# Two-layer decoder with mLSTM and MoE on 8 cores: the end of an mLSTM group moves from VectorE to three engines, with eight hidden buffers, a 3:1 split of key masks, and a new order of steps

## The chip, the cores and the metric

One Trainium2 chip. The program runs on all 8 of its cores at once, every core takes 16 of the 128 sequences, and no core waits for another. The metric is device time in microseconds (us) of the slowest core, from launch to the last store; the median of several executions is compared. All arithmetic is fp32, except three bf16 helpers (filler matmuls, causal masks, the expert selector).

## The reference, cut to what matters

The input is x (128 sequences, 64 tokens, 128 features) and a context of the same shape. Six residual parts follow one another:

```python
x = x + linear_attention(layernorm(x))                 # "la": 16 heads, rope, relu
x = x + mlstm(q=layernorm(x), k=ctx, v=ctx)            # "ml": 8 heads, causal gates
x = x + moe(layernorm(x))                              # "r0" router top 2 of 8, "se" SiLU experts + shared
y = layernorm(x); x = x + y + softmax_attention(affine_layernorm(y))   # "at", causal, 16 heads, rope
x = x + softmax_attention(layernorm(x), ctx, ctx)      # "at", cross
x = x + moe(layernorm(x))                              # "r1" router top 2 of 20, "le" linear experts
```

The part that the change rewrites is the end of the mLSTM cell, where h is the output of the cell over all heads:

```python
mu = h.mean(axis=-1, keepdims=True)
var = h.var(axis=-1, keepdims=True)
return (h - mu) / jnp.sqrt(var + LN_EPS) * ln_scale
```

## The kernel before, in words

A core holds its 1024 tokens as 8 tiles of 128 partitions, and works on them in 4 groups j = 0 to 3 of two tiles (TG = 2, 256 tokens). x stays in SBUF from the first load to the last store. Each of the seven stages (la, ml, r0, se, at, r1, le) is a function that returns one routine for each engine; a group passes through the stages in order, and several groups are in different stages at once.

What sets the order on each engine is the table STEPS (lines 28 to 248): for each stage, engine and step it holds a tick for each group. Every engine walks over the ticks and issues what is due at each, so the table is the full order of the instructions of TensorE ("pe"), ScalarE ("act"), VectorE ("dve") and GpSimd ("pool"). Between the engines only semaphores count. An engine that waits holds up all that is queued behind it. The last part, "zeros", says how many filler matmuls (line 295, on a tile of zeros, results never read) TensorE issues ahead of a step; they are there to keep it busy while it would wait.

The places of the change:

- **The end of an mLSTM group.** VectorE computes h of a group and its mean and variance (step "last", lines 834 to 861). ScalarE turns the variance into 1/sqrt with Ln and Exp (line 744, in the helper at lines 353 and 357); for the last group GpSimd does it (lines 368 and 373). Then, in step "add", VectorE runs four scalar_tensor_tensor instructions of 128x128: (h - mean) * ln_scale for both tiles (line 866), and hn * rstd + x for both (line 870). The result x is read by the router r0: VectorE takes its statistics, ScalarE its roots, GpSimd normalises it (line 1029), TensorE turns it (line 960), ScalarE copies it (line 991), and then the experts' first matmuls can use it.
- **The hidden buffers of the experts.** se runs 8 units for each group: TensorE computes the two halves of a unit (line 1175), ScalarE takes the SiLU (line 1154), VectorE multiplies them into hid[unit number % HB] (line 1230, HB = 4); for 6 of 8 units VectorE also multiplies by the routing weight (line 1237), and TensorE multiplies by the second weights (line 1208). Line 1228 makes VectorE wait until the buffer's unit of HB units ago was read.
- **The key masks of the attentions.** For each of 8 groups of "at" (4 causal, 4 cross) the keys are multiplied by 4 member masks: two by GpSimd (line 1336) and two by ScalarE (line 1411). The scores on TensorE (line 1459) wait for both.

Other names that are spoken of: the mLSTM scores are lines 758 to 771 (the last two read argL and argR, which GpSimd makes from VectorE's scans, lines 668 and 671), ml_q_tok is ScalarE's normalisation of the mLSTM query (line 729, two instructions of the same form as the new ones), ml_ln_shift (line 386) is GpSimd's small -mean * rstd for it. The first score group to follow them is scaled by ml_dE (line 709) and ml_cT (line 857).

## Time and profile before

| what | us |
|---|---|
| median of three runs | 247.35 (247.24 to 248.4) |
| the profiled execution: its time | 247.07 |
| its span on the slowest core (core 2) | 245.0 |
| spans of the 8 cores | 242.6 to 245.0 |
| TensorE busy (2199 matmuls) | 228.6, 93% |
| VectorE busy | 187.9, 77% |
| ScalarE busy | 155.1, 63% |
| GpSimd busy | 76.4, 31% |

The span runs from the first to the last instruction of one core; 2.07 us of the profiled execution's time lie outside it. "Busy" of TensorE holds the filler matmuls as well. The profile's chain of work that ended last gives 60% of the span to TensorE, 16% to VectorE, 12% to ScalarE, 7% to issue and 1% to GpSimd.

### The profile page before, as it was taken

The numbers are of one execution on the slowest core, as the hardware profiler recorded it, in microseconds if no ns is written. First come the engines' busy times: TensorE is split into PE (matmuls) and PEld (weight loads), VectorE is DVE, ScalarE is ACT, GpSimd is POOL, SyncE is SP. The second block draws the span as 40 slices with busy tenths as digits, with TensorE's granted clock in tenths as the row PEclk, the third lists the DMA queues.
The fourth block names the chain that finished last, engine by engine and source line by source line (L and its number), as shares of the span: only waits on it lengthen the run. The fifth ranks groups of instructions, "written<-read, shape, count | busy, mean of one in ns | idle before, by whom it ended". The sixth has DMA issues, their size and how long they took to land.

```text
span 245.0 us, 6137 instructions; the slowest of 8 cores (242.6 to 245.0 us)
## 1 busy us (share of the span) xinstructions
PE 228.6 (93%) x2199; PEld 157.4 (64%) x2199; DVE 187.9 (77%) x592; ACT 155.1 (63%) x404; POOL 76.4 (31%) x139
## 2 busy tenths in 40 slices
PE   8699988889999999999899998978999999999995
PEld 2356766666778777886676877856766734444455
DVE  2649879888968867588998887588767498999952
ACT  2336856543735633347889787789988783877630
POOL 8364455462140012150450413203100004262700
PEclk9889999999999999999999998999999999999999
DMA  6999300000000000000000000000000000000000
GB/s 157 303 328 329 116 0 4 3 3 1 3 0 0 3 1 1 0 0 3 0 3 4 0 4 3 0 3 3 0 3 5 0 0 3 0 0 23 21 24 21
DMA packets 2189, 8.41 MB, mean 34 GB/s; under 512 B 240, under 2 KB 1264, under 8 KB 1776
## 3 DMA queue, kind: packets, MB, share of 16 engines
q1 hardware_dynamic: 1872, 7.36, 9.4%
q10 hardware_dynamic: 288, 0.66, 1.1%
q8 instruction: 18, 0.29, 0.5%
q14 instruction: 11, 0.09, 0.1%
HBM read 7.50 MB, written 0.52 MB: 33 GB/s over the span
## 4 chain that ended last, share of the span: by engine, by line
PE 60%; DVE 16%; ACT 12%; issue 7%; DMA 2%; POOL 1%; SPq 0%; DVEq 0%; ACTq 0%; POOLq 0%
PE psum L1686 14%; PE psum L1175 6%; PE psum L1511 5%; PE psum L1434 4%; PE psum L1208 4%; PE psum L454 2%; DMA x<-in_x 2%; PE psum L1711 2%; ACT at_pT L1388 2%; ACT at_vB L1361 2%; PE psum L1527 2%; PE psum L1459 1%; DVE at_nm L1573 1%; PE psum L1491 1%; DVE se_hid L1230 1%
## 5 line engine op out<-in xcount | busy, mean ns | idle before, releaser
L1686 PE MATMUL psum<-pack_last,r_xT 128*128 128x512 f32 x80 | 37.3, 598 | 0.1
L1175 PE MATMUL psum<-r_xT,pack_late 128*128 128x256 f32 x120 | 30.4, 385 | 0.7 <-DVE se_hid L1230 0.5
L1573 DVE TENSOR_REDUCE at_nm<-psum 128x8 f32<-128x512 f32 x32 | 21.8, 682 | 7.2 <-PE psum L1459 7.0
L1730 DVE SCALAR_TENSOR_TENSOR le_acc<-psum,r_rw,le_acc 128x128 f32<-128x128 f32 x88 | 23.7, 343 | 2.6 <-issue 1.9
L1175 PEld LDWEIGHTS psum<-r_xT,pack_late 128*128 128x128 f32 x120 | 21.5, 190 | 5.4 <-DVE se_hid L1230 2.4
L1652 ACT ACTIVATE le_prod<-psum,r_rw 128x128 f32<-128x128 f32 x64 | 17.2, 373 | 11.4 <-PE psum L1686 11.4
L1577 DVE TENSOR_TENSOR at_prob<-psum,at_nm 128x512 f32<-128x512 f32 x32 | 22.1, 692 | 1.1
L1434 PE MATMUL psum<-pack_first,at_prob 128*128 128x128 f32 x128 | 20.7, 286 | 2.4 <-ACT at_pT L1388 2.0
L1686 PEld LDWEIGHTS psum<-pack_last,r_xT 128*128 128x128 f32 x80 | 13.9, 190 | 13.6 <-issue 11.3
L1388 ACT ACTIVATE at_pT<-psum 128x512 f32<-128x512 f32 x32 | 18.9, 592 | 4.8 <-PE psum L1434 4.4
L1383 ACT ACTIVATE at_prob<-at_prob 128x512 f32<-128x512 f32 x32 | 19.3, 627 | 1.6 <-DVE at_prob L1577 1.4
L1154 ACT ACTIVATE se_act_g<-psum 128x256 f32<-128x256 f32 x28 | 10.4, 381 | 14.3 <-PE psum L1175 8.2
L1434 PEld LDWEIGHTS psum<-pack_first,at_prob 128*128 128x128 f32 x128 | 14.7, 144 | 6.5 <-issue 4.2
L1511 PEld LDWEIGHTS psum<-at_vB,at_pT 128*64 128x64 f32 x512 | 16.1, 139 | 3.8 <-issue 2.8
L1511 PE MATMUL psum<-at_vB,at_pT 128*64 128x18 f32 x512 | 17.4, 213 | 0.0
L295 PE MATMUL psum<-idle_zeros 128*128 128x512 bf16 x49 | 15.5, 419 | 1.0 <-POOL idle_zeros L288 1.0
L1230 DVE TENSOR_TENSOR se_hid<-psum,se_act_g 128x256 f32<-128x256 f32 (+1 forms) x32 | 12.8, 417 | 4.1 <-ACT se_act_g L1154 1.8
L308 ACT ACT_TABLE_LOAD x11 | 14.1, 1283 | 1.8 <-POOL ln_eps L1861 1.6
L1336 POOL TENSOR_TENSOR at_km<-at_ra,pack_late 128x256 f32<-128x256 f32 x16 | 9.5, 612 | 17.2 <-ACT at_ra L1377 16.9
L1341 POOL TENSOR_TENSOR at_ra<-at_ra,at_rb 128x256 f32<-128x256 f32 x8 | 5.7, 730 | 25.8 <-DVE at_rb L1541 25.8
L1208 PE MATMUL psum<-se_hw,pack_late 128*128 128x256 f32 x48 | 13.4, 385 | 0.0
L1237 DVE TENSOR_TENSOR se_hw<-psum,se_hid 128x256 f32<-128x256 f32 x24 | 9.7, 419 | 4.0 <-PE psum L1196 3.3
(227 smaller groups left out, 488.4 us busy)
## 6 DMA issues: line engine op xcount, KB each, us to landing
pack_late<-in_late SPq DMA_DIRECT2D x1, 2796.0 KB, 18.9
pack_last<-in_last SPq DMA_DIRECT2D x1, 1420.5 KB, 24.5
ctx_rows<-in_ctx_rows SPq DMA_DIRECT2D x1, 1024.0 KB, 10.3
x<-in_x SPq DMA_DIRECT2D x4, 128.0 KB, 6.3
ctx_tokens<-in_ctx SPq DMA_DIRECT2D x1, 512.0 KB, 19.7
out<-x SPq DMA_DIRECT2D x4, 128.0 KB, 1.7
pack_mid<-in_mid SPq DMA_DIRECT2D x1, 409.0 KB, 7.3
pack_early<-in_early ACTq DMA_DIRECT2D x1, 392.0 KB, 6.5
```

Of the source, the lines that this page charges most:

```text
L295: pe.matmul(bank.ap, self.zeros[:, :], self.zeros[:, :].unsqueeze(1).to_broadcast([P, bank.ap.shape[-1] // P, P]), start=True, stop=True)
L1175: mm = pe.matmul(bank.ap[:, TOK * half:TOK * half + TOK], w1[:, half, unit, :], xT[:, TOK * k:TOK * k + TOK], start=True, stop=True)
L1208: mm = pe.matmul(out_ps, w2[:, unit, :], by_unit, start=(unit == 0), stop=(unit == UNITS - 1))
L1383: act.activation(p, p, ACT.Exp, scale=SCALE).then_inc(exp_done, 1)
L1388: act.activation(pT[:, k % 2, half, :], pT_b.ap, ACT.Copy).then_inc(pT_done, 1)
L1434: mm = pe.transpose(pT_b.ap[:, P * c:P * c + P], prob[:, k % 2, gr, P * pr:P * pr + P], g.ident[:, :])
L1511: mm = pe.matmul(o_ps[q, k % PPG, 2 * VW * n:2 * VW * n + 2 * VW], pT[:, k % 2, half, P * c + SEQ * i:P * c + SEQ * i + SEQ], vB[:, j % VB ...
L1573: dve.tensor_reduce(nm[:, k % 2, gs, :], scores(half), AX.X, ALU.max).then_inc(nm_done, 1)
L1577: dve.tensor_tensor(prob[:, k % 2, gs, :].rearrange("p g (m k) -> p g m k", m=M), scores(half), nm[:, k % 2, gs, :].unsqueeze(3).to_broadc ...
L1652: op = act.activation(prod[:, j % 2, q, i, d], act_bank(n, q).ap[:, d], ACT.Copy, scale=rw[:, TG * j + q, C * c + e:C * c + e + 1])
L1686: pe.matmul(bank.ap, xT[:, P * m:P * m + P], we[:, c, :], start=True, stop=True).then_inc(ready, 1)
L1730: dve.scalar_tensor_tensor(out=acc[:, j % 2, q, :], in0=dve_bank(n, q).ap[:, D * e:D * e + D], scalar=rw[:, TG * j + q, C * c + e:C * c + ...
```

## The change

Four things change.

1. The end of an mLSTM group. GpSimd now computes -mean * rstd for both tiles (two 128x1 instructions, step "last_shifts"), ScalarE computes h * rstd + shift (two 128x128 ACTIVATE Identity, step "last_norm"), GpSimd multiplies both tiles by ln_scale (one 128x256 tensor_tensor, step "weigh"), and VectorE adds them to x (one 128x256 tensor_tensor). hn gets two buffers.
2. HB goes from 4 to 8. Unit 7 uses only half of the partitions of its buffer, which is now always the same one, so GpSimd clears the other half once.
3. Of the four key masks GpSimd does three and ScalarE one.
4. Every step gets a new tick, and the fillers new places (56 in all instead of 49).

```diff
-    hn = g.sb("ml_hn", [P, TG, D])
-    ln, ln_h = LayerNorm(g, "ml_ln", g.tiles, by_act=True), LayerNorm(g, "ml_lnh", TG, by_pool=[N - 1])
+    hn = g.sb("ml_hn", [P, 2, TG, D])
+    ln, ln_h = LayerNorm(g, "ml_ln", g.tiles, by_act=True), LayerNorm(g, "ml_lnh", g.tiles, by_pool=[N - 1], by_act=True)
...
+        for j in due(on_pool["last_shifts"], t):
+            ln_h.shifts(pool, TG * j, j)
+        for j in due(on_pool["weigh"], t):
+            pool.wait_ge(h_normed, TG * j + TG)
+            pool.tensor_tensor(hn[:, j % 2, :, :], hn[:, j % 2, :, :], lns[:, :].unsqueeze(1).to_broadcast([P, TG, D]),
+                               ALU.mult).then_inc(hn_done, 1)
...
+        for j in due(on_act["last_norm"], t):
+            act.wait_ge(ln_h.shifted, TG * j + TG)
+            if j >= 2:
+                act.wait_ge(x_new, j - 1)
+            for k in range(TG):
+                n = TG * j + k
+                act.activation(hn[:, j % 2, k, :], h[:, j % 2, k, :], ACT.Identity, bias=ln_h.shift[:, n:n + 1],
+                               scale=ln_h.scale(n)).then_inc(h_normed, 1)
...
         for j in due(on_dve["add"], t):
-            u = j % 2
-            ln_h.wait_roots(dve, j)
-            for k in range(TG):
-                dve.scalar_tensor_tensor(out=hn[:, k, :], in0=h[:, u, k, :], scalar=ln_h.mean(k), in1=lns[:, :],
-                                         op0=ALU.subtract, op1=ALU.mult).then_inc(hn_done, 1)
-            for k in range(TG):
-                dve.wait_ge(hn_done, TG * j + k + 1)
-                op = dve.scalar_tensor_tensor(out=g.x[:, TG * j + k, :], in0=hn[:, k, :], scalar=ln_h.scale(k),
-                                              in1=g.x[:, TG * j + k, :], op0=ALU.mult, op1=ALU.add)
-            op.then_inc(x_new, 1)
+            rows = g.x[:, TG * j:TG * j + TG, :]
+            dve.wait_ge(hn_done, j + 1)
+            dve.tensor_tensor(rows, rows, hn[:, j % 2, :, :], ALU.add).then_inc(x_new, 1)
...
-    HB = 4
+    HB = 8
...
+        pool.memset(hid[HALF:P, UNITS - 1, :], 0.0).then_inc(cleared, 1)
+        pool.wait_ge(cleared, 3)
...
-            for m in range(M // 2, M):
+            for m in range(1, M):
...
-            for m in range(M // 2):
-                op = act.activation(km[:, j % 2, :, m, :], by_row(ra[:, j % 2, 1, :]), ACT.Copy, scale=m_member[:, m:m + 1])
-            op.then_inc(km_done, 1)
+            act.activation(km[:, j % 2, :, 0, :], by_row(ra[:, j % 2, 1, :]), ACT.Copy, scale=m_member[:, 0:1]).then_inc(km_done, 1)
...
-        "ml_values": (0, 0, 0, 0, 2, 1, 0, 2),
-        "ml_floor": (0, 3, 1, 2),
-        "r0_turn": (0, 4, 0, 0),
+        "ml_values": (0, 0, 1, 0, 0, 5, 0, 0),
+        "ml_floor": (0, 0, 6, 0),
+        "r0_turn": (0, 4, 6, 0),
```

What the table moves is read best in the order of the instructions. The first place is TensorE at the end of the mLSTM, from the scores of the last group on. Before (line 295 is a filler, 960 the turn of the router's input, 983 the router's logits, 798 and 787 the end of the mLSTM, 1175 the experts' first matmuls):

```order
L771 MATMUL psum<-ml_argR,pack_mid 128x256 x4
L295 MATMUL psum<-idle_zeros 128x512 x4
L960 MATMUL psum<-pack_first,r_xn 128x128 x2
L295 MATMUL psum<-idle_zeros 128x512 x3
L983 MATMUL psum<-pack_mid,r_xT 128x8 x4
L295 MATMUL psum<-idle_zeros 128x512 x2
L798 MATMUL psum<-pack_first,ml_floor 64x8 x4
L787 MATMUL psum<-ml_vB,ml_cT 64x34 x8
L295 MATMUL psum<-idle_zeros 128x512 x2
L787 MATMUL psum<-ml_vB,ml_cT 64x34 x8
L960 MATMUL psum<-pack_first,r_xn 128x128 x2
L1175 MATMUL psum<-r_xT,pack_late 128x256 x6
```

Now (the same lines are 298, 970, 993, 815, 804 and 1187):

```order
L788 MATMUL psum<-ml_argR,pack_mid 128x256 x4
L298 MATMUL psum<-idle_zeros 128x512 x4
L970 MATMUL psum<-pack_first,r_xn 128x128 x2
L993 MATMUL psum<-pack_mid,r_xT 128x8 x4
L804 MATMUL psum<-ml_vB,ml_cT 64x34 x16
L815 MATMUL psum<-pack_first,ml_floor 64x8 x4
L1187 MATMUL psum<-r_xT,pack_late 128x256 x2
L298 MATMUL psum<-idle_zeros 128x512 x6
L970 MATMUL psum<-pack_first,r_xn 128x128 x2
L1187 MATMUL psum<-r_xT,pack_late 128x256 x6
L1195 MATMUL psum<-pack_first,r_rw 8x128 x2
L1187 MATMUL psum<-r_xT,pack_late 128x256 x11
```

One unit of the experts (the row 128x256 x2) now stands ahead of the third group's turn, six fillers stand between them, and the fillers ahead of the logits and the values are gone.

The second place is GpSimd from the third mLSTM group to the router's third norm. Before (1029 is the router's norm, 668 and 671 make argL and argR, 681 the masked keys):

```order
L668 TENSOR_TENSOR ml_argL<-ml_gg,pack_mid 128x128
L671 TENSOR_TENSOR ml_argR<-ml_cm,pack_mid 128x256
L681 TENSOR_TENSOR ml_kE<-ml_kT,pack_mid 128x4x64 x2
L1029 TENSOR_SCALAR r_xn<-x,r_ln_mv,r_ln_rstd 128x128 x4
L668 TENSOR_TENSOR ml_argL<-ml_gg,pack_mid 128x128
L671 TENSOR_TENSOR ml_argR<-ml_cm,pack_mid 128x256
L1029 TENSOR_SCALAR r_xn<-x,r_ln_mv,r_ln_rstd 128x128 x2
```

Now (1039, 677, 680 and 690; 671 is the new multiplication by ln_scale, 389 with ml_lnh_shift the new shifts):

```order
L680 TENSOR_TENSOR ml_argR<-ml_cm,pack_mid 128x256
L389 TENSOR_SCALAR ml_ln_shift<-ml_ln_mv,ml_ln_rstd 128x1 x2
L690 TENSOR_TENSOR ml_kE<-ml_kT,pack_mid 128x4x64 x2
L389 TENSOR_SCALAR ml_lnh_shift<-ml_lnh_mv,ml_lnh_rstd 128x1 x2
L671 TENSOR_TENSOR ml_hn<-ml_hn,pack_mid 128x256
L1039 TENSOR_SCALAR r_xn<-x,r_ln_mv,r_ln_rstd 128x128 x2
L677 TENSOR_TENSOR ml_argL<-ml_gg,pack_mid 128x128
L680 TENSOR_TENSOR ml_argR<-ml_cm,pack_mid 128x256
L1039 TENSOR_SCALAR r_xn<-x,r_ln_mv,r_ln_rstd 128x128 x2
L701 COPY ml_vB<-ctx_rows 64x16x16 x2
L389 TENSOR_SCALAR ml_lnh_shift<-ml_lnh_mv,ml_lnh_rstd 128x1 x2
L671 TENSOR_TENSOR ml_hn<-ml_hn,pack_mid 128x256
```

The norm of the router's group 1 stood ahead of the last argL and argR and now stands behind them; two new steps for each group stand in the same queue.

## Rows read from the trace of the kernel before

**Rows 1.** Cores: span of each and its mean granted clock.

```profile
core 1: 244.4 us, clock 0.993
core 2: 245.0 us, clock 0.986
```

**Rows 2.** Windows, core 2: us; busy PE, PEld, DVE, ACT, POOL; clock, DMA share, GB/s.

```profile
11.10:61.10 50.00, 46.34 (x668) 31.96 (x669) 39.87 (x140) 27.15 (x80) 26.44 (x47) 0.97 0.31 103
61.10:111.10 50.00, 49.16 (x259) 39.32 (x264) 37.60 (x131) 24.91 (x60) 10.39 (x18) 1.00 0.00 1
111.10:180.00 68.90, 64.01 (x891) 48.94 (x891) 57.12 (x128) 57.52 (x140) 17.34 (x28) 0.98 0.01 2
180.00:205.00 25.00, 24.01 (x227) 14.41 (x225) 17.05 (x60) 21.49 (x53) 2.42 (x5) 1.00 0.01 1
```

**Rows 3.** The first of these windows, of the filler matmuls of line 295 alone.

```profile
11.10:61.10 50.00, 6.77 (x22) 1.92 (x22) 0.97 0.31 103
```

**Rows 4.** Timeline of VectorE: start, duration, instructions; ends of groups 0 and 2.

```profile
40.92 0.58 DVE L866 SCALAR_TENSOR_TENSOR ml_hn<-ml_h,ml_lnh_mv,pack_mid 128x128 f32<-128x128 f32 x2
...
41.95 1.22 DVE L857 TENSOR_TENSOR ml_cT<-psum,ml_dE 128x1024 f32<-128x1024 f32 x1
...
51.51 0.28 DVE L896 SCALAR_TENSOR_TENSOR ml_gg<-psum,pack_mid,ml_cs 128x64 f32<-128x64 f32 x1
...
55.64 0.61 DVE L870 SCALAR_TENSOR_TENSOR x<-ml_hn,ml_lnh_rstd,x 128x128 f32<-128x128 f32 x2
```

**Rows 5.** Groups by line: count, busy us, mean ns of one, idle before.

```profile
L1411 ACT ACTIVATE at_km<-at_ra,pack_late 128x256 f32<-128x256 f32 x16 | 7.2, 502 | 0.8 <-POOL at_ra L1341 0.7
...
L1336 POOL TENSOR_TENSOR at_km<-at_ra,pack_late 128x256 f32<-128x256 f32 x16 | 9.5, 612 | 17.2 <-ACT at_ra L1377 16.9
...
L729 ACT ACTIVATE ml_q_tok<-x,ml_ln_shift,ml_ln_rstd 128x128 f32<-128x128 f32 x8 | 3.5, 484 | 0.7 <-POOL ml_ln_shift L386 0.6
...
L386 POOL TENSOR_SCALAR ml_ln_shift<-ml_ln_mv,ml_ln_rstd 128x1 f32<-128x1 f32 x8 | 2.0, 265 | 6.9 <-ACT ml_ln_rstd L357 6.8
```

**Rows 6.** Timeline of GpSimd: router norms of groups 1 and 2.

```profile
52.53 1.57 POOL L1029 TENSOR_SCALAR r_xn<-x,r_ln_mv,r_ln_rstd 128x128 f32<-128x128 f32 x2 [1.43 <-PE psum L960]
54.06 0.40 POOL L668 TENSOR_TENSOR ml_argL<-ml_gg,pack_mid 128x128 f32<-128x128 f32 x1
...
57.99 1.57 POOL L1029 TENSOR_SCALAR r_xn<-x,r_ln_mv,r_ln_rstd 128x128 f32<-128x128 f32 x2 [2.96 <-ACT r_ln_rstd L357]
```

**Rows 7.** Timeline of TensorE: end of the mLSTM, first units of the experts.

```profile
55.09 0.71 PE L771 MATMUL psum<-ml_argR,pack_mid 32*128 32x256 f32 x8
55.73 1.04 PE L295 MATMUL psum<-idle_zeros 128*128 128x512 bf16 x4
...
57.51 1.03 PE L983 MATMUL psum<-pack_mid,r_xT 128*128 128x8 f32 x8
...
60.87 0.44 PE L960 MATMUL psum<-pack_first,r_xn 128*128 128x128 f32 x2
61.14 2.76 PE L1175 MATMUL psum<-r_xT,pack_late 128*128 128x256 f32 x12
```

**Rows 8.** Timeline of VectorE: first and last of seven router instructions, batch 0.

```profile
58.58 0.19 DVE L1073 COPY r_lg<-psum 128x32 f32<-128x32 f32 x1 [0.43 <-PE psum L983]
...
59.87 0.19 DVE L1078 SCALAR_TENSOR_TENSOR r_rest<-r_pick,r_lg 128x32 f32<-128x32 f32 x1
```

**Rows 9.** Window 150 to 154 us: core 1 first, then core 2.

```profile
150.00:154.00 4.00, 3.32 (x52) 2.73 (x45) 3.90 (x10) 3.14 (x8) 0.72 (x1) 1.00 0.01 4
...
150.00:154.00 4.00, 3.35 (x16) 3.09 (x16) 3.25 (x7) 1.90 (x4) 0.72 (x1) 0.61 0.02 4
```

**Rows 10.** Timeline of VectorE: one instruction of line 845, twice.

```profile
37.68 0.49 DVE L845 TENSOR_SCALAR ml_den<-ml_den 128x16 f32<-128x16 f32 x1
...
45.45 0.17 DVE L845 TENSOR_SCALAR ml_den<-ml_den 128x16 f32<-128x16 f32 x1
```

**Rows 11.** Timeline of GpSimd at the first of these.

```profile
37.52 0.62 POOL L671 TENSOR_TENSOR ml_argR<-ml_cm,pack_mid 128x256 f32<-128x256 f32 x1
```

More of the change, by code:

```diff
@@ L95 @@
         "pe": {
-            "turn": (48, 50, 55, 72),
-            "logits": (51, 79),
+            "turn": (48, 50, 56, 67),
+            "logits": (51, 70),
         },
         "act": {
-            "copy": (56, 59, 63, 76),
-            "exp": (61, 82),
-            "roots": (53, 55, 60, -1),
+            "copy": (58, 62, 68, 80),
+            "exp": (65, 85),
+            "roots": (56, 59, 66, -1),
         },
         "pool": {
-            "norm": (26, 27, 29, 32),
-            "powers": (-1, -1, -1, 31),
-            "setup": (17,),
+            "norm": (29, 31, 35, 40),
+            "powers": (-1, -1, -1, 39),
+            "setup": (14,),
         },
         "dve": {
-            "weights": (46, 75),
-            "stats": (35, 38, 42, 55),
-            "best": (44, 68),
-            "second": (45, 70),
+            "weights": (48, 72),
+            "stats": (35, 39, 44, 53),
+            "best": (42, 62),
+            "second": (46, 69),
         },
@@ L117 @@
         "pe": {
-            "turn": (264, 271, 279, 293),
-            "logits": (277, 283, 299),
-            "hidden": (275, 281, 295),
+            "turn": (267, 271, 279, 293),
+            "logits": (277, 282, 300),
+            "hidden": (274, 280, 295),
         },
         "act": {
-            "copy": (216, 225, 229, 240),
-            "exp": (230, 239, 244),
-            "roots": (205, 219, 227, 236),
-            "gelu": (226, 231, 242),
-            "norm": (206, 220, 228, 237),
+            "copy": (223, 227, 234, 243),
+            "exp": (233, 242, 249),
+            "roots": (209, 219, 231, 240),
+            "gelu": (230, 235, 246),
+            "norm": (217, 225, 232, 241),
         },
         "pool": {
-            "norm": (55, 56, 57, 59),
+            "norm": (63, 64, 65, 68),
             "powers": (-1, -1, -1, -1),
@@ L134 @@
             "weights": (198, 209, 216),
[L135 to L137 removed]
+            "stats": (184, 189, 194, 206),
+            "best": (196, 201, 213),
+            "second": (197, 208, 215),
         },
@@ new lines @@
+            "scores": (156, 162, 171, 178, 187, 193, 202, 212, 218, 225, 231, 238, 243, 248, 254, 263),
+            "values": (173, 183, 196, 197, 205, 214, 223, 227, 236, 242, 249, 255, 260, 265, 273, 276),
+            "rows": (136, 155, 172, 181, 208, 220, 234, 245),
+            "v": (148, 165, 180, 203, 215, 229, 240, 257),
+            "qk": (140, 157, 174, 189, 213, 226, 237, 247),
+            "weigh": (195, 207, 217, 230, 250, 258, 272, 283),
+            "final": (201, 210, 221, 233, 252, 262, 275, 290),
@@ L184 @@
-            "turn": (120, 123, 129, 130, 133, 137, 139, 143, 147, 149, 152, 157, 160, 165, 168, 169, 174, 177, 183, 186, 192, 194, 197, 200, 204, 207, 210, 212, 215, 218, 221, 224),
-            "rows": (105, 111, 126, 136, 158, 170, 182, 193),
-            "masks": (114, 122, 134, 145, 163, 176, 188, 198),
-            "roots": (-1, -1, 116, 125, 150, 159, 173, 189),
-            "base": (94, 110, 127, 144, -1, -1, -1, -1),
+            "final": (151, 158, 167, 183, 205, 214, 229, 237),
+            "values": (118, 126, 136, 157, 168, 182, 197, 213),
@@ new lines @@
+            "qk": (-1, -1, -1, -1, 162, 177, 190, 202),
+            "exp": (120, 122, 130, 131, 134, 137, 140, 144, 145, 147, 148, 152, 163, 164, 169, 171, 172, 174, 180, 187, 188, 193, 194, 195, 200, 203, 208, 210, 211, 216, 221, 224),
+            "turn": (124, 127, 133, 135, 138, 141, 143, 146, 149, 153, 156, 160, 166, 170, 173, 176, 181, 184, 186, 192, 196, 198, 201, 206, 207, 212, 215, 218, 220, 222, 226, 228),
+            "rows": (111, 119, 129, 142, 159, 175, 185, 199),
+            "masks": (115, 123, 139, 150, 165, 178, 191, 204),
@@ L207 @@
+            "rotate_rest": (118, 131, 141, 148, -1, -1, -1, -1),
+            "norm": (86, 114, 135, 140, 155, 162, 170, 177),
+            "stats": (81, 110, 127, 136, 153, 158, 166, 174),
         },
```

206 lines of the change are left out of this document (98 added, 108 removed).

## The prediction

> **What bounds the kernel now.** I read the cores first: core 2 is the longest, core 1 only 0.6 us shorter [rows 1]. The profiled execution took 247.07 us, 245.0 of them on core 2 and 2.07 outside its span; it is 0.28 below the median of 247.35, and I sum against 247.07. A difference of 0.5% (1.24 us) is about what a measurement of this kernel can tell from no change.
>
> Then the windows by stage [rows 2]. TensorE is the busiest engine in all four, but not in the same way. In the experts' stretch (61.1 to 111.1) it works 49.16 of 50.00 us: nothing but 0.84 us can be gained there. In the first 50 us it shows 46.34, and 6.77 of these are 22 filler matmuls [rows 3], so 50.00 - 46.34 + 6.77 = 10.4 us are waits, covered or open, on the other engines. In the attention (111.1 to 180) it works 64.01 of 68.90 us, with ScalarE at 57.52 and VectorE at 57.12 (83% each); then 24.01 of 25.00. TensorE's real work is the same after the change, so time can only come out of its waits: at most 10.4 us of mLSTM, 0.8 of experts, and 4.9 of attention.
>
> **The change part by part.**
>
> **A, the end of an mLSTM group.** VectorE sheds four 128x128 instructions. In group 0 they run from 40.92 to 41.95, 1.03 us [rows 4]. The addition of one 128x256 tensor that replaces them has no row of its own; half of the four is 0.5, and I take 0.45, so VectorE gains about 0.6 us a group, 2.3 in all. ScalarE gets two Identity instructions of the form of ml_q_tok, 484 ns each, 0.97 a group, 3.9 in all; GpSimd gets two shifts of 265 ns and a 128x256 tensor_tensor of 612 ns (both forms have a row), 1.14 a group, 4.6 in all [rows 5]. Neither is full, but the path from h to x was VectorE alone behind its roots, and now passes through GpSimd, ScalarE, GpSimd and VectorE.
>
> What the new order gives: GpSimd made argL of the last group at 54.06, though its input gg was ready at 51.79 (51.51 + 0.28) [rows 4], because the router's norm of group 1 stood ahead of it and itself waited 1.43 us for TensorE [rows 6]. That norm now stands behind it. This removes up to 2.3 us (54.06 - 51.79) before the last scores. What the new order takes: ScalarE's new pair of group 1 (0.97) stands in ScalarE's queue where the gates of the last group are prepared, and by the order of TensorE shown above 4 fillers stay behind the last scores while 6 come ahead of the third router turn. I take the end of the last scores as unchanged, 55.80 (55.09 + 0.71) [rows 7].
>
> From there to the router's third turn, step by step. Four fillers 1.04 and a turn 0.27 (the first turn's start to the next row, 61.14 - 60.87), 57.1; ScalarE's copy of it 0.4, 57.5, an estimate below its 0.48 for a norm. ScalarE's pair for group 2, 0.97, 58.5; GpSimd's weighing 0.61, 59.1. VectorE is by then in the seven router instructions of a batch, which took 58.58 to 60.06 (59.87 + 0.19) [rows 8] behind logits that ended at 58.54 (57.51 + 1.03) [rows 7]; they start about the same time, so the addition runs from 60.0 to 60.45. In the kernel before x was there at 56.25 (55.64 + 0.61) [rows 4] and the norm began at 57.99 [rows 6], 1.74 later; the norm takes 1.57 and the turn 0.27. So 60.45 + 1.74 + 1.57 + 0.27 = 64.0, where TensorE began the experts' first run of units at 61.14. One unit (12 matmuls are three units, 2.76, so 0.92) now stands ahead of that turn and is worked meanwhile. That leaves 64.0 - 61.14 - 0.92 = 1.9 us later; since VectorE's saving of 0.6 us in groups 0 and 1 lies ahead of this, I take **+1.7**. Bounds: -2.3, if the freed argL comes through whole and VectorE meets the addition before the seven; +3.0, if the addition and the norm's roots each also meet a queue of one more instruction of 0.6.
>
> **B, eight hidden buffers.** VectorE waits only for the unit before the last seven. In the experts' window all that TensorE can gain is its 0.84 us of idle time [rows 2]; with one or two fillers behind it, at most 1.2. I take **-1.0** (0 to -1.2): with the units ahead, VectorE may also work off the stretch that A delays. The extra clearing on GpSimd lies in its idle time before the first norm, so 0, and if that cover were gone it would be one instruction of some 0.2 to 0.6.
>
> **C, the key masks.** ScalarE sheds one of its two mask instructions for each of 8 groups, 502 ns each, 4.0 us, in the stretch where it is busy 83%; GpSimd gets 8 of 612 ns, 4.9 us, where it is busy 17.34 of 68.90 [rows 2, 5]. The masks of a group now take three in a row, 1.84, instead of 1.22 beside ScalarE's 1.00: if the scores wait for them it costs 0.6 a group, but TensorE has the weighing and turns of other groups to do. VectorE stays as full as it was, and it is the other 83%, so a shed ScalarE gives back less than its 4.0. I take **-1.5**: a third of the 4.0, rounded up for the new order. Bounds: +1.0 (two late masks) and -3.2 (eight times the 0.4 that ScalarE gives net).
>
> **D, the clock.** In 150 to 154 us core 2 was granted 0.61 on average, a part of it at the lower level of 1.2 GHz, and core 1 had 1.00 [rows 9]. Still core 1 is only 0.6 us shorter [rows 1]: the dip was mostly absorbed. It came where TensorE had little to do between the parts; a new order may move it. I take **-0.4** (0 to -0.6).
>
> Sum: +1.7 - 1.0 - 1.5 - 0.4 = -1.2, so 247.07 - 1.2 = **245.9 us**, 1.45 below the median, 0.6%.
>
> **The rivals.**
>
> **Even.** The additions to ScalarE and GpSimd and the reliefs are off the path: the attention gives only half (C -0.7), A costs what B gives and 0.7 more. 247.07 + 0.7 - 0.7 = 247.1. For it speaks that TensorE sits at 93% and its real work is untouched; against it the 4.9 us of idle time beside an 83% ScalarE.
>
> **Slower: TensorE waits at the third router turn.** The one mechanism is the longer path of A. h of group 2 must pass four engines, each with its own queue, and every unit of the experts for groups 2 and 3 comes behind it. TensorE has one unit and 6 fillers to bridge it. The experts' stretch has no slack that could give it back (49.16 of 50.00), so the whole +1.7 stays unless the attention gives as much. With B at 0, C and D at -0.1 together: 247.07 + 1.7 - 0.1 = 248.7. It decides as soon as B, C and D together give less than 1.7. For it speaks that VectorE was the only engine in that path and the change saves it only 0.6 there; against it the order of TensorE above, which puts a unit ahead.
>
> **Slower: VectorE and GpSimd collide.** The same instruction of line 845 took 0.49 us at 37.68 and 0.17 at 45.45 [rows 10]; in the first case GpSimd's argR ran from 37.52 to 38.14 [rows 11], which covers it, so such a meeting costs VectorE 0.32. The change puts 20 more long instructions on GpSimd (4 weighings, 8 masks, 8 shifts), most of them beside a busy VectorE: 20 x 0.32 = 6.4 at the most, with half of it on the path and the relief taken off, +2: 249.1. Against it: the 16 instructions that VectorE sheds met GpSimd too.
> The Trainium skill, page "SBUF — State Buffer", section "Who interferes with whom", says the same of the mechanism: VectorE and GpSimd share a port pair as an exclusive lock, a VectorE instruction that reads two operands from SBUF contends with GpSimd's reads, and the loser waits for the whole instruction of the other. By that rule each new mask that is met could cost VectorE up to the mask's whole time; the pair of rows above agrees in kind, and shows it (0.32 us) for an instruction with a single tensor input too.
>
> **The change not doing what it says.** The two masks might simply never be a limit, and B might not let VectorE run ahead. Both are inside "even".
>
> **How the numbers follow.** My forecast 0.55: within the spread of its terms 0.42 falls below 246.1 and 0.13 between. Even 0.17. Slower at the turn 0.22, collisions 0.06. Faster by over 0.5% (below 246.1): 0.42. Within 0.5%: 0.13 + 0.17 = 0.30. Slower by over 0.5% (above 248.6): 0.22 + 0.06 = 0.28. The range: downwards the bounds with A at 0 give 247.07 - 1.2 - 2.3 - 0.4 = 243.2, C at 2.3 between its bound and my value; A at its best bound besides I leave out, one in ten. Upwards 249.2 holds the turn and the collisions, with one in ten beyond. Range 243.2 to 249.2; the forecast's own is 244.5 to 247.0.
>
> **What the profile after would show.** A right: line 671 of GpSimd at about 0.6, two Identity of some 0.48 on ScalarE, argL of the last group no longer behind a router norm, and the first long run of the experts beginning near 64, less one unit. Wrong: TensorE waiting over 1 us ahead of it, or none. B right: the window of the experts busy over 49.5 of 50, and no wait on the buffer. C right: ScalarE about 53.5 busy in the attention, the stretch from the end of the experts to the last product shorter by 1.5; wrong: scores that wait for GpSimd's masks. D right: no core below 1.00 around 150. Collisions: line 845 or the additions at double their time with GpSimd beside them. The prediction as a whole is wrong if the first experts come later than 65, or if the attention is as long as before.

## The result, and the profile after

The changed kernel takes **251.11 us** (median of 4, 250.52 to 251.62) against 247.3 us of the kernel before in the same comparison: ratio **1.0126, 95% interval 1.0071 to 1.0182**, slower by about 3.1 us by the ratio (the medians alone differ by 3.8). I had forecast 245.9 and a range that ended at 249.2.

The cores first, those of the changed kernel (compare [rows 1]):

```profile
core 2: 246.7 us, clock 1.000
...
core 7: 249.4 us, clock 0.986
```

The slowest core is 4.4 us longer than the slowest before, but it is an exception: the median core went from 244.15 to 247.4 (+3.2). Core 7 is 2.7 us longer than core 2, and it had lost all of it by 41 us. Here are TensorE's last four matmuls of the linear attention (line 484 before, 487 now) and VectorE's last addition of the program (line 1737 before, 1749 now), on core 7 before, then on core 2 and core 7 of the changed kernel:

```profile
38.05 0.71 PE L484 MATMUL psum<-pack_early,la_atT 128*128 128x128 f32 x4
...
240.00 0.42 DVE L1737 TENSOR_TENSOR x<-psum,le_acc 128x256 f32<-128x256 f32 x1 [2.57 <-PE psum L1711]
...
38.43 0.61 PE L487 MATMUL psum<-pack_early,la_atT 128*128 128x128 f32 x4
...
244.12 0.42 DVE L1749 TENSOR_TENSOR x<-psum,le_acc 128x256 f32<-128x256 f32 x1 [2.57 <-PE psum L1723]
...
41.10 0.61 PE L487 MATMUL psum<-pack_early,la_atT 128*128 128x128 f32 x4
...
246.83 0.42 DVE L1749 TENSOR_TENSOR x<-psum,le_acc 128x256 f32<-128x256 f32 x1 [2.58 <-PE psum L1723]
```

A part of the 2.7 us is the clock: core 7 shows 0.66 in the window 13 to 18 us, where core 2 shows 1.00. It shows a low clock once more in the window 60 to 65 us (core 2, then core 7: us; busy PE, PEld, DVE, ACT, POOL; granted clock, DMA share, GB/s), but that fall cost it nothing that shows at the end:

```profile
60.00:65.00 5.00, 3.63 (x19) 2.56 (x17) 4.34 (x22) 3.63 (x8) 3.09 (x6) 1.00 0.02 5
...
60.00:65.00 5.00, 5.00 (x51) 3.33 (x51) 4.37 (x23) 2.37 (x6) 1.99 (x3) 0.66 0.02 5
```

The start of these four matmuls serves as a **mark** for all that follows. I call the time from the mark to the start of that addition the **rest** of a core. In the changed kernel it is 205.6 to 205.7 us on every core. In the kernel before it is 201.9 to 202.1 on the four cores whose clock held all that time, and 203.4 to 203.5 on the other four, whose clock fell at about 150 us. So the changed kernel works 3.7 us longer where the clock holds. The median core shows less of it, because half of the cores before had paid 1.5 us to the clock.

To find where the time is, I take core 7 before (242.6 us) and core 2 after (246.7), which both had clock 1.00 up to 230 us, and merge the intervals of TensorE's timeline without the filler matmuls: what is left of each stretch is time without a matmul of the computation in flight.

| stretch, us | before | after | change |
|---|---|---|---|
| 0 to 30, linear attention | 10.25 | 10.81 | +0.6 |
| 30 to 50, mLSTM | 4.13 | 3.89 | -0.2 |
| 50 to 66, its end, third router turn | 3.40 | 4.97 | +1.6 |
| 66 to 110, experts | 0.45 | 0.35 | -0.1 |
| 110 to 190, attention | 6.58 | 6.18 | -0.4 |
| 190 to 230 | 0.75 | 1.23 | +0.5 |
| 230 to 240, last stage | 0.11 | 1.94 | +1.8 |

They add up to 3.7 of the 4.1 us between these two cores. The first entry is regained by the end of the last mLSTM scores, which is 54.76 on the one core and 54.75 on the other. Of the two large entries, the one at 50 to 66 us is where I had a term; the largest is where I had none.

**The third router turn.** TensorE's timeline of the changed kernel, core 2 (start, us, instructions, idle time before and what ended it; compare [rows 7]):

```profile
54.14 0.61 PE L788 MATMUL psum<-ml_argR,pack_mid 32*128 32x256 f32 x8
54.68 1.04 PE L298 MATMUL psum<-idle_zeros 128*128 128x512 bf16 x4
...
58.68 1.13 PE L1187 MATMUL psum<-r_xT,pack_late 128*128 128x256 f32 x4
59.65 1.46 PE L298 MATMUL psum<-idle_zeros 128*128 128x512 bf16 x6
62.48 0.44 PE L970 MATMUL psum<-pack_first,r_xn 128*128 128x128 f32 x2 [1.37 <-POOL r_xn L1039]
62.75 2.75 PE L1187 MATMUL psum<-r_xT,pack_late 128*128 128x256 f32 x12
```

The six fillers end and TensorE still waits 1.37 us for GpSimd's norm of group 2. What that norm waited for, in VectorE's, ScalarE's and GpSimd's timelines:

```profile
56.25 0.87 ACT L758 ACTIVATE ml_hn<-ml_h,ml_lnh_shift,ml_lnh_rstd 128x128 f32<-128x128 f32 x2
...
57.20 0.64 POOL L671 TENSOR_TENSOR ml_hn<-ml_hn,pack_mid 128x256 f32<-128x256 f32 x1 [1.08 <-ACT ml_hn L758]
60.84 1.58 POOL L1039 TENSOR_SCALAR r_xn<-x,r_ln_mv,r_ln_rstd 128x128 f32<-128x128 f32 x2 [3.00 <-ACT r_ln_rstd L360]
...
57.52 0.19 DVE L1083 COPY r_lg<-psum 128x32 f32<-128x32 f32 x1 [0.42 <-PE psum L993]
...
59.01 0.42 DVE L882 TENSOR_TENSOR x<-x,ml_hn 128x256 f32<-128x256 f32 x1
```

The weighing ends at 57.84, but VectorE is in the router's seven instructions until 58.97; the addition follows at 59.01. This is the chain of the prediction, nearly link for link: from the end of the last scores to the long run of units it forecast 8.2 us (55.80 to 64.0), and 54.75 to 62.75 are 8.0. The freed argL was made 1.8 us earlier than before (51.20 against 53.03), and the last scores ended no earlier.

**The last stage.** TensorE, core 2 after:

```profile
228.76 1.88 PE L1698 MATMUL psum<-pack_last,r_xT 128*128 128x512 f32 x4
232.58 0.38 PE L1704 MATMUL psum<-pack_first,r_rw 128*20 128x128 f32 x2 [1.94 <-DVE x L1749]
```

It waits 1.94 us for an addition of VectorE. VectorE ahead of it, then GpSimd in the same time (the router's instructions 128x40, and GpSimd's folds of the products):

```profile
227.51 1.11 DVE L1070 SCALAR_TENSOR_TENSOR r_pick<-r_pre,r_eq 128x40 f32<-128x40 f32 x1
228.66 0.77 DVE L1094 TENSOR_TENSOR r_pick<-r_pick 128x40 f32<-128x40 f32 x1
229.46 0.20 DVE L1058 TENSOR_REDUCE r_den<-r_ex 128x2 f32<-128x40 f32 x1
229.69 0.17 DVE L1059 RECIPROCAL r_den<-r_den 128x2 f32<-128x2 f32 x1
229.88 1.29 DVE L1060 TENSOR_TENSOR r_pick<-r_pick,r_ex 128x40 f32<-128x40 f32 x1
231.21 0.77 DVE L1061 TENSOR_TENSOR r_rw<-r_pick,r_den 128x40 f32<-128x40 f32 x1
232.01 0.42 DVE L1749 TENSOR_TENSOR x<-psum,le_acc 128x256 f32<-128x256 f32 x1
```

```profile
227.29 1.28 POOL L1675 TENSOR_TENSOR le_prod<-le_prod 128x512 f32<-128x512 f32 x1 [4.54 <-ACT le_prod L1664]
228.64 0.72 POOL L1677 TENSOR_TENSOR le_prod<-le_prod 128x256 f32<-128x256 f32 x1
229.44 0.46 POOL L1679 TENSOR_TENSOR le_prod<-le_prod 128x128 f32<-128x128 f32 x1
229.86 1.26 POOL L1675 TENSOR_TENSOR le_prod<-le_prod 128x512 f32<-128x512 f32 x1
231.20 0.72 POOL L1677 TENSOR_TENSOR le_prod<-le_prod 128x256 f32<-128x256 f32 x1
```

Laid side by side, four small VectorE instructions that read two tensors (lines 1070, 1094, 1060 and 1061) each end 0.05 to 0.07 us after the fold that they meet (228.62 and 228.57, 229.43 and 229.36, 231.17 and 231.12, 231.98 and 231.92), where 0.20 is what each takes alone. The four cost 3.94 instead of 0.8 us. The two between them, which read one tensor, ran beside the third fold at 0.20 and 0.17. The folds stood there before as well. What the new table moved is the router. Before, sixteen of VectorE's products (line 1730) followed the second pass of the last batch. Core 7 before, VectorE, then GpSimd:

```profile
221.89 0.20 DVE L1060 SCALAR_TENSOR_TENSOR r_pick<-r_pre,r_eq 128x40 f32<-128x40 f32 x1
...
222.36 4.23 DVE L1730 SCALAR_TENSOR_TENSOR le_acc<-psum,r_rw,le_acc 128x128 f32<-128x128 f32 x16
```

```profile
224.85 1.27 POOL L1663 TENSOR_TENSOR le_prod<-le_prod 128x512 f32<-128x512 f32 x1 [4.83 <-ACT le_prod L1652]
```

Now all sixteen precede it, eight ahead of the first pass and eight between the two, and the second pass lies under the folds. The Trainium skill, page "SBUF — State Buffer", section "Who interferes with whom", says that the engine that comes second waits for the whole instruction of the other; these four pairs agree, as in each the fold had begun first.

### The profile page after: what moved, and what is told of

Read it like the earlier page. It is cut to its first block, busy times and chain, and to the rows that moved or that the text cites. A ratio compares the mean times of both kernels' runs of the same rounds, so it can differ in the third digit from the quotient of the medians.

```text
span 249.4 us, 6164 instructions; the slowest of 8 cores (246.7 to 249.4 us)
## 1 busy us (share of the span) xinstructions
PE 231.9 (93%) x2206; PEld 157.8 (63%) x2206; DVE 186.1 (75%) x580; ACT 155.2 (62%) x404; POOL 85.7 (34%) x160
## 4 chain that ended last, share of the span: by engine, by line
PE 66%; DVE 15%; ACT 8%; issue 6%; DMA 3%; SPq 0%; DVEq 0%; ACTq 0%
PE psum L1187 11%; PE psum L1698 8%; PE psum L1222 6%; PE psum L1446 4%; PE psum L1523 3%; DVE le_acc L1742 3%; DMA x<-in_x 3%; PE psum L298 3%; PE psum L1471 3%; ACT at_vB L1375 2%; PE psum L1723 2%; PE psum L457 2%; DVE at_nm L1585 2%; PE psum L1503 2%; ACT at_pT L1402 2%
## 5 line engine op out<-in xcount | busy, mean ns | idle before, releaser
L1698 PE MATMUL psum<-pack_last,r_xT 128*128 128x512 f32 x80 | 36.7, 597 | 0.3 <-DVE le_acc L1742 0.3
L1187 PEld LDWEIGHTS psum<-r_xT,pack_late 128*128 128x128 f32 x120 | 22.2, 194 | 3.5 <-DVE se_hid L1244 0.7
L1350 POOL TENSOR_TENSOR at_km<-at_ra,pack_late 128x256 f32<-128x256 f32 x24 | 14.0, 614 | 23.9 <-ACT at_ra L1391 23.6
L1446 PE MATMUL psum<-pack_first,at_prob 128*128 128x128 f32 x128 | 20.1, 280 | 2.1 <-ACT at_pT L1402 1.6
L298 PE MATMUL psum<-idle_zeros 128*128 128x512 bf16 x56 | 18.5, 457 | 2.8 <-ACT la_vo L546 1.8
L1446 PEld LDWEIGHTS psum<-pack_first,at_prob 128*128 128x128 f32 x128 | 13.9, 141 | 8.0 <-issue 6.9
L1222 PE MATMUL psum<-se_hw,pack_late 128*128 128x256 f32 x48 | 14.0, 390 | 0.2 <-DVE se_hw L1251 0.2
L1675 POOL TENSOR_TENSOR le_prod<-le_prod 128x512 f32<-128x512 f32 x6 | 7.6, 1270 | 17.7 <-ACT le_prod L1664 17.7
L298 PEld LDWEIGHTS psum<-idle_zeros 128*128 128x128 bf16 x56 | 6.1, 115 | 11.1 <-issue 5.7
## 6 DMA issues: line engine op xcount, KB each, us to landing
ctx_rows<-in_ctx_rows SPq DMA_DIRECT2D x1, 1024.0 KB, 11.5
```

Source lines behind the costliest of these rows:

```text
L298: pe.matmul(bank.ap, self.zeros[:, :], self.zeros[:, :].unsqueeze(1).to_broadcast([P, bank.ap.shape[-1] // P, P]), start=True, stop=True)
L1187: mm = pe.matmul(bank.ap[:, TOK * half:TOK * half + TOK], w1[:, half, unit, :], xT[:, TOK * k:TOK * k + TOK], start=True, stop=True)
L1222: mm = pe.matmul(out_ps, w2[:, unit, :], by_unit, start=(unit == 0), stop=(unit == UNITS - 1))
L1446: mm = pe.transpose(pT_b.ap[:, P * c:P * c + P], prob[:, k % 2, gr, P * pr:P * pr + P], g.ident[:, :])
L1698: pe.matmul(bank.ap, xT[:, P * m:P * m + P], we[:, c, :], start=True, stop=True).then_inc(ready, 1)
```

## The experiments

A ratio is to the kernel before on the same chip, with its 95% interval. "Median span" is that of the 8 cores of one profiled execution: 244.15 before, 247.4 after. "Rest" is the length defined above, on cores whose clock held in it if nothing else is said: 201.9 to 202.1 before, 205.7 after.

**The order of the last router batch.** One swap in VectorE's table of the changed kernel ("second" of the router r1, "products" of the linear experts):

```diff
-            "second": (197, 208, 215),
+            "second": (197, 208, 214),
...
-            "products": (199, 200, 202, 203, 204, 207, 211, 212, 214, 218, 219, 221),
+            "products": (199, 200, 202, 203, 204, 207, 211, 212, 215, 218, 219, 221),
```

> The changed kernel with one swap in VectorE's order: the second pass of the last router batch goes ahead of the eight products that now precede it, as in the kernel before. Theory: the 1.94 us for which TensorE waits at 230.6 in the changed kernel comes from that pass meeting GpSimd's two sets of folds, so the wait shrinks to under 0.3 us and the time falls by 1.7 to 2.0 us, to about 249.2, ratio to the kernel before about 1.007. Rival, that the wait comes from everything being 2 us late there (the folds move along with the products): the wait stays above 1.5 us and the time at 251.

Ratio 0.9993 (0.9959 to 1.0026), median span 245.3. The second pass takes 0.20 an instruction again, and TensorE has no idle time in the stretch:

```profile
230.00:240.00 10.00, 10.00 (x43) 5.48 (x42) 7.29 (x26) 4.75 (x18) 2.80 (x4) 1.00 0.09 28
```

The swap takes 2.1 us from the median span and from the rest (203.6), more than the 1.7 to 2.0 expected, and leaves no measurable difference to the kernel before. The weights, which come after the products, still meet the folds there (0.39 and 0.77 us on core 2), and TensorE does not wait for them.

The folds made small, with the order left:

```diff
-            pool.tensor_tensor(p[:, 0, :], p[:, 0, :], p[:, 1, :], ALU.add)
+            pool.tensor_tensor(p[:, 0, 0:1], p[:, 0, 0:1], p[:, 1, 0:1], ALU.add)
```

(and the same for the other two of each set.)

> The changed kernel with all its folds of GpSimd on one column instead of 512, 256 and 128 (so most of the sum over the experts' products is left out; the instructions, their order and their semaphores stay). Theory of the collision: the four router instructions that took 1.11, 0.77, 1.29 and 0.77 us fall to about 0.2 each, TensorE's wait of 1.94 us to about 0, and the span by 1.5 to 2.0 us. Rival, that the order alone makes VectorE late: the wait stays above 1.2 us, since only VectorE's own queue counts.

The first of the four, at the same place in the same order, and the addition:

```profile
227.50 0.20 DVE L1070 SCALAR_TENSOR_TENSOR r_pick<-r_pre,r_eq 128x40 f32<-128x40 f32 x1
...
229.05 0.42 DVE L1749 TENSOR_TENSOR x<-psum,le_acc 128x256 f32<-128x256 f32 x1 [0.21 <-PE psum L1723]
```

The wait is gone, median span 245.0 (one execution, 249.16; the longest core is 247.3). So it is the meeting, not the length of VectorE's queue. The reverse, the new order in the kernel before (products 7 and 8 at 212 and 214, passes of batch 2 at 213 and 215):

> The kernel before with the changed kernel's order of VectorE in the last router batch alone (two products ahead of the first pass, one between the passes). Theory: the second pass and the weights meet GpSimd's folds, TensorE waits 1.5 to 2.0 us for VectorE's addition near 229, and the time rises by as much, ratio 1.006 to 1.008. Rival, that the changed kernel's tail is late only with the other steps of its order: under 0.5 us, ratio within 1.002.

TensorE waits 2.06 us for the addition (core 1), median span 245.75 (+1.6), rest 204.2 (+2.2), ratio 1.0165 (1.0114 to 1.0217), above what I expected; three cores of this profile (mean clock 0.966 to 0.986) also spent stretches at the lower level, and two of them fell to it in 230 to 240 us, behind this wait.

**The end of an mLSTM group.** The old four instructions of VectorE back in the changed kernel:

```diff
-            dve.wait_ge(hn_done, j + 1)
-            dve.tensor_tensor(rows, rows, hn[:, j % 2, :, :], ALU.add).then_inc(x_new, 1)
+            ln_h.wait_roots(dve, j)
...
+                dve.scalar_tensor_tensor(out=hn[:, u, k, :], in0=h[:, u, k, :], scalar=ln_h.mean(TG * j + k), in1=lns[:, :],
+                                         op0=ALU.subtract, op1=ALU.mult).then_inc(hn_done, 1)
```

(For group 2 the addition and the statistics also move ahead of cT, and the roots ahead of the last floor.)

> The changed kernel with the old end of an mLSTM group: VectorE's four instructions of 128x128, no work of ScalarE and GpSimd for it; for group 2 the addition and the statistics stand ahead of cT as before, and ScalarE's roots of that group ahead of the last floor. Theory: TensorE's wait of 1.37 us at the third router turn goes and the experts' long run begins 1.2 to 2.0 us earlier; the tail is as late as before, so the time is 249.3 to 249.9, ratio 1.008 to 1.011. Rival, that the new order of everything else holds the turn: it begins within 0.4 us of 62.5 and the time stays at 251.

Neither the expected gain nor the rival. The norm of group 2 was ready at 59.97 on core 5, the six fillers stand in its way, and TensorE waits 0.68 for cT, which now stands behind the four. Counted from the mark the long run begins 0.8 us earlier than in the changed kernel (23.5 instead of 24.3), and the rest is 205.5 on the two cores whose clock held: 0.1 to 0.2 shorter. The time is longer all the same, ratio 1.0164 (1.0110 to 1.0217). Six of 8 cores have a clock of 0.50 to 0.76 in 60 to 65 us, where the changed kernel had two, and their rests are 207.1 to 208.7.

The new end, with its addition ahead of the router's seven:

> The changed kernel with its new end of an mLSTM group, but for group 2 VectorE's addition and statistics ahead of the router's seven instructions, and ScalarE's roots ahead of the last floor. If it is the place in VectorE's queue that costs, the third turn begins 1.0 us earlier (61.5 instead of 62.5) and the time falls by 0.5 to 1.0; if it is the length of the chain through ScalarE and GpSimd (weighing ends at 57.84), the turn moves by under 0.4 us, and the router's weights come later instead.

The turn comes at 63.42 on core 7, whose mark is at 39.54: 23.9 us behind it, against 24.1 in the changed kernel. So the place of the addition was not what held the turn. The router's copy of its logits (line 1083) now waits for the addition, and TensorE 1.18 us for that copy. The rest is 206.0 on the two cores whose clock held, 0.3 longer; six cores fell to a lower clock and have 207.5 to 208.9. Ratio 1.0168 (1.0075 to 1.0262).

The fair comparison takes the fillers away from both kinds (in r0_turn 6 becomes 0), on after_tail:

> after_tail with the old end of an mLSTM group (as in after_mlold) and without the six fillers ahead of the third router turn. In after_mlold GpSimd had finished the norm at 59.97, but the turn began at 62.35 behind the fillers. Theory of the chain: without them the turn begins at 61.0 to 61.3 and TensorE has lost 1.0 to 1.3 us less at 70 us than in the changed kernel; time 0.996 to 0.999 of the kernel before if the clock keeps up, median span 244.0 to 244.5. Rival, that the fillers keep the clock up: the turn is as early, but most cores show a clock below 0.8 in 60 to 65 us and the ratio is above 1.003.

> after_tail without the six fillers ahead of the third router turn, with the new end of an mLSTM group. The turn waits for GpSimd's norm (1.37 us behind the fillers), so it stays at 62.4 to 62.6 and TensorE's loss of other work is the same: median span within 0.3 of 245.3. If the gap of 2.8 us that is then open lowers the clock, 4 or more of 8 cores show less than 0.8 in 60 to 65 us and the ratio is 1.004 to 1.010 instead of 0.999.

Old end 1.0029 (0.9987 to 1.0071), median span 245.2; new end 1.0078 (1.0036 to 1.0120), 247.55; the intervals overlap. The old end's turn is at 60.97 on core 5 as expected, 2.1 us earlier than the new end's. TensorE then waits 0.97 for VectorE at 64.05, only 0.7 us of other work is regained by 75 us, and at the end 0.1: the rest is 203.5 on that core, against 203.6 on the one core of the new end whose clock held. In this order the two ends cost the same. What lies between the two ratios is the clock, which took 1.4 to 2.8 us from seven cores with the new end and 0.3 to 2.0 us from seven with the old. In 60 to 65 us 7 (old end) and 6 (new end) of 8 cores are below 1.00. For the new end that is the absence of the fillers: in after_tail, with them, one core is, and lost 0.1 us by it. For the old end the fillers did not prevent it: in after_mlold six cores fell and lost 1.6 to 3.2 us.

> after_tail with 12 fillers instead of 6 ahead of the third router turn. TensorE stood idle 1.37 us there behind six fillers, and in some cores the granted clock fell to 0.66 or 0.75 in the window 60 to 65 us. If the wait lowers the clock, the fill (six more of about 0.26 us, 1.5 us) costs nothing, no core is below 1.00 in 60 to 65, and the slowest core comes 0.3 to 1 us closer to the median of the cores. If the clock falls for another reason, the cores with a low clock there are as many as before; if the fillers delay the turn, all cores are 0.2 us longer.

Ratio 1.0038 (1.0012 to 1.0064), median span 245.45: one core with a low clock, as with six, and it lost 1.5 us. The other seven have 203.6, as with six. The last six fillers buy nothing.

The new end alone, in the old order:

> The kernel before with the new end of an mLSTM group alone (its steps set in beside the old order; the additions of the groups stand one step later, behind cT, in front of the router's seven instructions). Theory that the chain through ScalarE and GpSimd is what costs at the third router turn: group 2's x is ready 2 to 3 us later than in the kernel before (56.25 there on the longest core), the third turn moves from 60.87 to 62.5 or later, TensorE waits ahead of it, and the time rises by 1.2 to 2.5 us, ratio 1.005 to 1.010. Rival, that the new order of all else made the loss: the turn moves by under 0.5 us, ratio within 1.003.

Ratio 1.0449 (1.0415 to 1.0483): 11 us, far over both. TensorE on core 3:

```profile
41.74 0.32 PE L828 MATMUL psum<-ml_qT,pack_mid 128*32 128x64 f32 x8 [1.22 <-ACT ml_fl L712]
...
45.31 1.99 PE L775 MATMUL psum<-ml_qT,ml_kE 32*128 32x64 f32 x32
```

ScalarE's pair for group 0 stands ahead of its copy of qT for group 2, so TensorE waits 1.22 instead of the 0.64 that the kernel before shows. From 44 us on it works at the lower level: the same 32 matmuls take 1.99 instead of 1.12. In 40 to 50 us seven cores show 0.66 to 0.78 (not all eight, as the expectation below has it; core 1 waited the same 1.22 us and kept 1.00). The third turn is at 65.90 on core 3, some 5.6 us later counted from the mark, and half of that is the clock. To see whether the wait does it, two more fillers ahead of it ("ml_floor" (0, 3, 1, 2) becomes (0, 5, 1, 2)):

> before_mlend with two more fillers ahead of the second floor turn (5 instead of 3). There TensorE then waited 1.22 us for qT at 40.5, and from 44 its clock fell in all 8 cores (0.66 to 0.78 over 40 to 50 us). If the wait lowers the clock, the fillers shorten it to about 0.7 us, most cores show over 0.9 in 40 to 50 and the median span falls from 250.6 by 1 to 2.5 us; if it is not that wait, 7 or 8 cores are below 0.8 as before.

The wait is 0.78 (core 3). Window 40 to 50 us, first a core of before_mlend, then the same core with the two fillers:

```profile
40.00:50.00 10.00, 8.40 (x129) 6.18 (x127) 6.28 (x24) 4.35 (x15) 5.05 (x13) 0.67 0.01 2
```

```profile
40.00:50.00 10.00, 7.66 (x146) 5.30 (x143) 7.44 (x27) 6.74 (x21) 5.55 (x14) 1.00 0.01 2
```

Seven of 8 cores have 1.00 there, and the median span falls from 250.75 to 248.6. All eight waited 0.78, the one that fell (0.72) as well. Core 0 kept its clock all through, with a span of 247.6 and a rest of 206.85. That is the price of the new end in the old order with the clock held: 4.9 us, 2.8 of them at the third turn (62.76 with the mark at 38.17, against 59.83 with 38.05) and most of the others among the experts, where TensorE's time without work of its own in 66 to 110 us is 3.0 instead of 0.45.

**The masks.** In the old order:

> The kernel before with the 3:1 split of the key masks alone, in the old order. Theory: ScalarE at 83% in the attention is relieved of 4.0 us and TensorE's waits from 111 to 180 us shrink by 0.4 to 0.9 us (what the changed kernel showed there), time -0.4 to -0.9, ratio 0.996 to 0.998. Rival: three masks in a row on GpSimd make scores wait, ratio 1.001 to 1.005. Second rival: nothing, within 0.001.

Ratio 0.9943 (0.9903 to 0.9982), median span 241.95, better than the best I expected. TensorE's time without work of its own in 110 to 190 falls from 6.6 to 6.05 us, and the rest falls by 0.9, to 201.1, on the cores whose clock held. What is left of the gain is the clock: in 150 to 160 us all 8 cores have 1.00 where four had 0.83 to 0.87. And undone in the changed order:

> after_tail with the old 2:2 split of the key masks in the changed kernel's order. The 3:1 split alone took 0.6 us of TensorE's waits between 110 and 190 us out of the kernel before. If it is worth the same here, TensorE loses 6.5 to 7.0 us in that stretch instead of 6.0 to 6.2, the median span is 245.6 to 246.3, and the time 0.5 to 1.5 us above after_tail (ratio 1.001 to 1.005); if the new order has already placed ScalarE's work so that the split no longer counts, the loss is within 0.2 us and the ratio 0.998 to 1.001.

Ratio 1.0080 (1.0047 to 1.0114), median span 247.0. The stretch after_tail, then with 2:2:

```profile
110.00:190.00 80.00, 75.14 (x1024) 55.17 (x1023) 64.59 (x149) 64.06 (x157) 23.23 (x40) 1.00 0.01 2
```

```profile
110.00:190.00 80.00, 73.67 (x1015) 54.01 (x1013) 64.81 (x149) 66.32 (x164) 18.57 (x32) 1.00 0.01 2
```

TensorE is busy 1.47 us less with as many fillers; without them its time without work of its own is 7.6 instead of 6.2 us. The relief is worth 1.5 us there and 1.8 in the rest (205.4 against 203.6), which is the rise of the median span (1.7).

**The buffers**, on top of the masks:

> The kernel before with the 3:1 masks and eight hidden buffers, in the old order. The mask run alone gave ratio 0.994 and a median span of 241.9. If the eight buffers are worth the 1.0 us that I forecast, even without a new order, the median span is 240.9 and the ratio 0.990; if the old order never waits for a buffer that VectorE has not got (its 8 waits of the experts' stretch are of another kind), the median span is 241.7 to 242.1 and the ratio 0.993 to 0.995.

Ratio 0.9912 (0.9863 to 0.9961), median span 241.55. It overlaps the masks alone, and the median spans differ by 0.4. The engines show no gain: the rest is 201.05 to 201.12 without the buffers and 201.05 to 201.21 with them, and TensorE's time without work of its own in 66 to 110 us is 0.45 in both on core 4. So the buffers give nothing in this order, and the difference of the spans lies ahead of the mark or behind the last addition. In this study it is the best version, and beats both kernels. HB = 4 in the changed order couldn't be tried: that order has VectorE fill eight buffers before it reads the first. So what they give within it isn't shown.

**The fillers of the linear attention.**

> after_tail with five fillers fewer in the linear attention (3 ahead of the first projection as before, instead of 5 + 1 and three single ones). TensorE had lost 10.2 to 10.4 us at 30 us in the kernel before and 10.8 to 11.7 in the changed one. If the fillers cause it, the loss at 30 us falls back to 10.2 to 10.4 and the median span from 245.3 to 244.6; if the new order of the stage causes it, it stays at 10.8 or more.

The edit takes away six fillers, not five: nine become three, where the kernel before has five. TensorE's time without work of its own in 0 to 30 us differs from core to core, so I give the median of the eight: 10.3 before, 11.5 in the changed kernel and in after_tail, 10.9 here. The rest is 203.6 to 203.7, as in after_tail, so all of the effect lies ahead of the mark. Cores without a fall of the clock are at 244.0 to 245.2; three cores fell near 12 us (0.59 and 0.72 in 11 to 17) and are at 246.6 to 247.1, where after_tail had none, the changed kernel one (core 7) and the kernel before three. The one timed execution was 248.88. The fillers cost some 0.6 us; whether they also keep the clock up there isn't shown.

All mends together:

> The changed kernel with all three mends: VectorE's last router order, five fillers fewer in the linear attention, 12 instead of 6 ahead of the third router turn. The mends gave undisturbed cores of 245.0 (order), 244.2 (fillers of the linear attention); the 12 fillers left one core of 8 with a low clock in 60 to 65. Expected by their sum: median span 244.2 and a slowest core within 1.5 of it, ratio 0.995 to 0.999, so still behind before_mask31_hb8 (0.991). Rival: without the five fillers the clock falls earlier, in over 3 cores, and the ratio is above 1.001.

Undisturbed cores 244.0 to 245.2 as summed, but five cores below 1.00, slowest 247.3, ratio 1.0023 (0.9984 to 1.0061). The mends don't add up: not distinguishable from after_tail.

## Why the prediction was wrong

It failed in the sum of its terms. The largest loss, 2.1 us in the last stage, had no term: it was put at nothing without a reason. And two of the three gains that were to pay for A did not come at their size: B gave 0.1 us at the most, and C 0.4 of its 1.5.

**A, the end of a group (+1.7).** The mechanism and its size at the turn were right: core against core the run of units begins 2.64 us later (62.75 against 60.11), and less the unit of 0.97 ahead of it that is 1.7. But the term took a delay at the turn for a delay of the program. What the new end costs hangs on the order: 4.9 us in the old one, 0.1 in the new one, where the old end comes to the turn 2.1 us earlier and finds VectorE late next. With the last stage mended and the same masks the new order is 2.4 us longer than the old one, whichever end it carries (203.5 and 203.6 against 201.1). With the new end TensorE shows 1.6 of this in 50 to 66 us and 0.5 in 190 to 230; which step of the order makes it stays open.

**B, eight buffers (-1.0).** Wrong. The row that I cited, 49.16 of 50.00 busy, had about half of its 0.84 us of idle time (0.45) ahead of 66 us, in the stretch that A delays. From 66 to 110 us there were 0.45 us to gain, and 0.35 remain. In the old order the buffers gave nothing.

**C, the masks (-1.5).** The size was right for the edit alone in the new order (-1.5 to -1.8); in the old one it was -0.9, and the clock besides. But I gave it to the changed kernel as a whole. The new order of the attention took 1.0 of it back: 6.6 before, 7.6 with 2:2 in the new order, 6.2 with 3:1.

**D, the clock (-0.4).** The direction was right, the size too small, and the reading behind it wrong. I took the dip at 150 us as mostly absorbed because core 1 without it was only 0.6 us shorter than core 2. But core 1 had come to the mark at 39.62, later than core 2 (39.10). Counted from the mark, the dip cost 1.5 us on each of the four cores that had it, core 2 among them, from which I summed. It went, as I hoped. Another came near 60 us on two of 8 cores and cost them 0.1 us or less (rest 205.71 and 205.74 against 205.60 to 205.69). It began ahead of the new wait, not behind it: the unit ahead of the six fillers (line 1187, x4) already took 2.07 us on both cores, instead of 1.13 on core 2. The 2 us by which core 7 exceeds the median were lost ahead of the mark. They may be chance, as the kernel before has cores that fell there too; but the other three executions also had a slowest core at 248.7 to 249.8, each time another one, and what delays it isn't shown.

**Not in the sum.** The last stage (+1.8 in the table, 2.1 by the swap) is the largest single loss. The linear attention has nine fillers instead of five (+0.6 in the table), which was regained by the last scores. I followed the moves of the order only at the places where the code changed. The third rival, VectorE and GpSimd in each other's way, named the right mechanism with the price of one meeting at 0.32 and its cause in the 20 new GpSimd instructions. The meetings that counted were with four of six old folds, up to 1.09 us each, and were made by a move in VectorE's order. Its time of 249.1 was near by luck.

## What to carry to other kernels

When a change comes with a new order, read the order's differences on every engine to the end of the program, and price each stage; the edit you look at may be the smaller part. Small instructions of VectorE laid under long ones of GpSimd take the long ones' time, so place them where GpSimd idles. An average of idle time over a stage is no gain until you have seen where in it the idle time lies, and a delay at one place is no delay of the program until you have seen that nothing else would have waited next. To compare cores, take a mark early in the program and count from it: that parts what the change did from what a core lost at its start or to the clock.

## What the runs showed of the hardware

The granted clock fell behind waits of TensorE in some cores and not in others. Behind 1.22 us of before_mlend 7 of 8 cores show 0.66 to 0.78 over 10 us, and one kept 1.00; behind 0.78 us with two fillers more, one of 8 fell. Behind the changed kernel's 1.94 us at 230 none fell, behind the 2.06 us of before_tail two of 8, and in after_tail_nofill one core kept 1.00 across 2.66 us. The two falls near 60 us in the changed kernel began ahead of its wait of 1.37. What decides which core falls, these runs don't show.

What a fall costs depends on what it meets. At 150 us, among matmuls of the attention, it cost 1.5 us on each of four cores. At 60 us in the changed kernel and in after_tail, ahead of a turn that waits for GpSimd anyway, it cost 0.1 on three cores: it lasted into a wait that was there anyway. Without the six fillers seven cores of after_tail_nofill fell between 59 and 65 us, most of them for longer, and it cost them 1.4 to 2.8.

The six fillers of 0.22 us each ahead of that turn were worth it (after_tail against after_tail_nofill, 0.9993 and 1.0078), and six more bought nothing (1.0038).
